# A vision transformer block with attention and a mixture of experts on one core: first expert's weights split earlier, second buffer for the one-hot rows, another order of work, 26 idle products before the first expert

**Trace summary.** One profiled execution on the slowest core, in us unless ns is written; L12 is line 12 of the kernel. 1 busy time (PEld: TensorE's weight loads), 2 busy tenths in 40 slices (PEclk: granted clock), 3 DMA queues, 4 the chain that ended last, 5 costly groups with the idle time before them and its releaser, 6 DMA issues. The chain is left out here.

```text
span 306.7 us, 8393 instructions
## 1 busy us (share of the span) xinstructions
PE 263.9 (86%) x2851; PEld 236.6 (77%) x2851; DVE 165.2 (54%) x491; ACT 148.8 (49%) x361; POOL 158.3 (52%) x237
## 2 busy tenths in 40 slices
PE   4589999999979998999611999998999989999930
PEld 3578988988958887887510899997999989999920
DVE  1598877475665865567591343444444444444410
ACT  1273667566634566776231535555545445455500
POOL 3354543535667755475872066445645465446641
PEclk9999999999999999999965799999999999999995
DMA  6977999999990010000123267878888878898862
GB/s 181 396 274 251 367 353 307 375 358 362 362 312 20 16 44 30 19 26 5 54 70 112 105 189 207 257 221 216 238 247 210 251 172 247 240 272 227 242 148 24
DMA packets 28652, 61.38 MB, mean 200 GB/s; under 512 B 2576, under 2 KB 20624, under 8 KB 28496
## 3 DMA queue, kind: packets, MB, share of 16 engines
q1 hardware_dynamic: 23152, 55.95, 54.6%
q0 software_dynamic: 5472, 5.08, 10.5%
HBM read 37.93 MB, written 23.08 MB: 199 GB/s over the span
## 5 line engine op out<-in xcount | busy, mean ns | idle before, releaser
L728 POOL DMA_INDIRECT out<-cx_t,to_row x32 | 60.2, 1880 | 66.3 <-issue 26.4
L1930 PE MATMUL score_ps<-w_s,cx_t 128*128 128x192 f32 x384 | 66.1, 328 | 0.0
L1930 PEld LDWEIGHTS score_ps<-w_s,cx_t 128*128 128x128 f32 x384 | 62.2, 190 | 0.0
L821 ACT CAST w_s<-stage 128x768 f16<-128x768 f32 x34 | 28.2, 830 | 56.7 <-DMA stage<-in_w 47.8
L1214 DVE TENSOR_TENSOR w_s<-stage,w_s 128x1536 f16<-128x1536 f32 x17 | 29.9, 1759 | 33.9 <-ACT w_s L821 33.9
L1536 PE MATMUL fill_ps<-cx_t,w_s 128*128 128x256 f16 x320 | 39.0, 279 | 1.0 <-DVE cx_t L1490 1.0
L1536 PEld LDWEIGHTS fill_ps<-cx_t,w_s 128*128 128x128 f16 x320 | 31.9, 100 | 6.2 <-issue 1.2
L1536 PE MATMUL fill_ps<-xn,wqkv 128*128 128x216 f16 (+2 forms) x360 | 34.3, 246 | 0.7 <-ACT xn L766 0.6
L1033 ACT ACTIVATE cx_t<-fill_ps,w_s 128x256 f32<-128x256 f32 x64 | 27.0, 476 | 13.3 <-PE fill_ps L1536 13.3
L1536 PEld LDWEIGHTS fill_ps<-xn,wqkv 128*128 128x128 f16 x360 | 29.1, 97 | 2.4 <-ACT xn L766 0.8
L1525 PE MATMUL tok_ps<-tokw,patch 128*128 128x192 f32 x108 | 21.5, 353 | 7.6 <-DMA tokw<-in_tok_w 4.4
(11 more groups left out here) (116 smaller groups left out, 446.4 us busy)
## 6 DMA issues: line engine op xcount, KB each, us to landing
z_slots<-blank SPq DMA_DIRECT2D x10, 1672.0 KB, 19.2
stage<-in_w SPq DMA_DIRECT2D x18, 768.0 KB, 6.5
w_s<-in_w SPq DMA_DIRECT2D x18, 579.0 KB, 4.8
cx_t<-z_slots SPq DMA_DIRECT2D x18, 209.0 KB, 3.0
patch<-in_patches SPq DMA_DIRECT2D x8, 384.0 KB, 8.1
stage<-in_w_qkv SPq DMA_DIRECT2D x6, 256.0 KB, 7.3
b2all<-in_b SPq DMA_DIRECT2D x1, 1536.0 KB, 19.0
out<-base_row SPq DMA_DIRECT2D x9, 96.0 KB, 1.9
```

Source lines behind the costliest of these rows:

```text
L728: pool.indirect_dma_start(out, bass.IndirectOffsetOnAxis(ap=to_row[:, buf, t:t + 1], axis=0), y[:, buf, t, :], None, compute_op=ALU.add).t ...
L821: return act.copy(w1_s[:, buf, 0, c, :], w1_stage[:, buf, c * F:(c + 1) * F])
L1930: mm = pe.matmul(score_ps[:, t, 0:D], hid[:, buf, k, t * P:(t + 1) * P], w2_s[:, buf, k * D:(k + 1) * D], start=k == 0, stop=k == FK - 1)
```

**Timings so far.**

| what | before |
|---|---|
| time, median of 3 | 308.41 us (307.42 to 309.73) |
| time of the profiled execution | 308.46 us |
| its span | 306.7 us |
| busy: TensorE, weight loads, VectorE, ScalarE, GpSimd | 86%, 77%, 54%, 49%, 52% |
| mean granted TensorE clock | 0.958 of full speed |
| last output projection (tile 8) on TensorE | 147.88 to 150.10 us |
| logits of tile 8 on TensorE, start | 154.01 us |
| product for the counts on TensorE | 156.84 us |
| last scatter of a row, issue / landing | 162.09 / 164.45 us |
| load of the first slots ends, turns on TensorE begin | 167.2 us |
| first expert's first product | 168.99 us |

**Computes.**

```python
h = layernorm(patchify(x) @ tok_W.T + tok_b)                 # 1152 x 768 by 768 x 192
xn = layernorm(layernorm(h)) * gamma + beta
q, k, v = split(xn @ w_qkv.T)                                # 192 x 2304
h = h + softmax(q @ k.T / 8) @ v @ w_out.T + b_out           # in each image and head
z = layernorm(h)
probs = softmax(z @ wr.T)                                    # 16 experts
gate = sum(one_hot(top2(probs)) * top_p)
y[e] = gelu(z @ w1[e].T + b1[e]) @ w2[e].T + b2[e]           # 192 -> 768 -> 192
out = h + z + sum over e of gate[e] * y[e]
```

**Patch.**

1. The first expert's high parts (`high(0, 0, 0)` and `high(0, 1, 0)` on ScalarE) and its low part (`low(0, 0)` on VectorE) are made within attention. Before, the second high part came after the last router step on ScalarE, and the low part after `slots(tile[8])` on VectorE.
2. `eqs` and `onehot` have two copies, used by turns by the parity of the tile. The waits in `mark` go back by one tile more.
3. The steps of SyncE, GpSimd, ScalarE, VectorE and TensorE stand in another order, with the same work. On TensorE `project(tile[7])` now stands ahead of `turn_z(tile[6])` and of both `attend(group[10], ...)`, and `ranks(tile[7])` ahead of `turn_z(tile[8])`. On VectorE `split_late(tile[8])` stands ahead of `choose(tile[8])` instead of behind `gates(tile[8])`, and `norm_late(tile[8])` behind `mark(tile[7])`.
4. After the product for the counts TensorE does 26 products of 512 columns of the f16 identity into `ctx_ps`, which nothing reads.

```diff
-        eqs = sb("eqs", [P, TOPK])
+        eqs = sb("eqs", [P, 2, TOPK])
-        onehot = sb("onehot", [P, TOPK, EXPERTS])
+        onehot = sb("onehot", [P, 2, TOPK, EXPERTS])
...
@@ ScalarE
             exp(group[4], 1)
+            high(0, 0, 0).then_inc(w1_high, 1)
...
             exp(group[6], 0)
+            high(0, 1, 0).then_inc(w1_high, 1)
...
             turn_z(tile[8])
+            split_late(tile[8])
             router_exp(tile[8])
-            split_late(tile[8])
-            high(0, 1, 0).then_inc(w1_high, 1)
             act.preload_act_table(ACT.Gelu)
...
@@ VectorE, mark
-                if due(d.no):
-                    dve.wait_ge(slot_f_ready, d.no)
-                dve.tensor_scalar(eqs[0:n, :], top_i[0:n, 0:TOPK], float(QS), None, ALU.mult).then_inc(eqs_ready, 1)
+                if due(d.no - 1):
+                    dve.wait_ge(slot_f_ready, d.no - 1)
+                dve.tensor_scalar(eqs[0:n, d.par, :], top_i[0:n, 0:TOPK], float(QS), None, ALU.mult).then_inc(eqs_ready, 1)
...
@@ VectorE, end of the order
             sums(group[8], 1)
+            low(0, 0)
             scores_less_max(group[9], 0)
...
             choose(tile[7])
+            mark(tile[7])
             norm_late(tile[8])
-            mark(tile[7])
+            ranks(tile[7])
             gates(tile[7])
-            ranks(tile[7])
             slots(tile[7])
+            split_late(tile[8])
             choose(tile[8])
             mark(tile[8])
             gates(tile[8])
-            split_late(tile[8])
             ranks(tile[8])
             slots(tile[8])
-            low(0, 0)
...
@@ TensorE, end of the order (after)
             turn_prob(group[10], 0)
             pe.wait_ge(h2_ready, 7)
             project(tile[7])
             pe.wait_ge(zt_ready, 6)
             turn_z(tile[6])
             attend(group[10], 0, 57)
             turn_prob(group[10], 1)
             pe.wait_ge(h2_ready, 8)
             logits(tile[6])
             attend(group[10], 1, 58)
...
             ranks(tile[6])
...
             turn_z(tile[7])
...
             project(tile[8])
...
             logits(tile[7])
...
             ranks(tile[7])
...
             turn_z(tile[8])
...
             logits(tile[8])
...
@@ TensorE, between the counts and the first expert
+            for _ in range(26):
+                pe.matmul(ctx_ps[:, :], ident16[:, :], ident16[:, :].unsqueeze(1).to_broadcast([P, 4, P]),
+                          start=True, stop=True)
 
             pe.sem_inc(hid_done, HID0)
             pe.wait_ge(most_ready, 1)
```

More of the change, by code:

```diff
@@ L449, in _ @@
             clear_round(3, 1)
-            store_base(tile[0])
             sp.wait_ge(fill_done, 27)
             clear_round(4, 0)
-            sp.wait_ge(fill_done, 29)
+            sp.wait_ge(fill_done, 28)
             clear_round(4, 1)
+            store_base(tile[0])
             store_base(tile[1])
@@ L622, in _ @@
             embed_scale(tile[6])
+            name_tokens(tile[1])
             normalise(group[2], 0)
+            carry(tile[5])
             normalise(group[2], 1)
-            carry(tile[5])
+            norm_scale(tile[6])
+            normalise(group[3], 0)
+            carry(tile[6])
             residual_scale(tile[0])
             norm_z(tile[0])
-            norm_scale(tile[6])
-            normalise(group[3], 0)
-            base(tile[0])
             normalise(group[3], 1)
-            split_z(tile[0])
             residual_scale(tile[1])
@@ L635, in _ @@
             normalise(group[4], 0)
+            base(tile[0])
+            base(tile[1])
+            split_z(tile[0])
             split_z(tile[1])
@@ L642, in _ @@
             normalise(group[5], 0)
-            name_tokens(tile[2])
-            base(tile[1])
+            send(tile[0], 1)
             scatter(tile[1])
-            split_z(tile[2])
             send(tile[1], 1)
@@ L649, in _ @@
             base(tile[2])
-            carry(tile[6])
             residual_scale(tile[3])
             norm_z(tile[3])
-            name_tokens(tile[3])
+            normalise(group[6], 0)
             embed_scale(tile[7])
-            normalise(group[6], 0)
+            name_tokens(tile[2])
             norm_scale(tile[7])
+            split_z(tile[2])
+            scatter(tile[2])
             residual_scale(tile[4])
             norm_z(tile[4])
-            carry(tile[7])
-            normalise(group[6], 1)
@@ L661, in _ @@
[L661 to L666, removed]
+            base(tile[3])
+            embed_scale(tile[8])
+            name_tokens(tile[3])
+            normalise(group[6], 1)
+            norm_scale(tile[8])
+            split_z(tile[3])
+            carry(tile[7])
             send(tile[2], 1)
             name_tokens(tile[4])
+            normalise(group[7], 0)
@@ L669, in _ @@
+            split_z(tile[4])
+            base(tile[4])
+            normalise(group[7], 1)
+            normalise(group[8], 0)
             scatter(tile[3])
-            split_z(tile[4])
             send(tile[3], 1)
[L672 to L675, removed]
             scatter(tile[4])
             normalise(group[8], 1)
-            send(tile[4], 1)
-            normalise(group[9], 0)
             residual_scale(tile[5])
@@ L681, in _ @@
             norm_z(tile[5])
-            split_z(tile[5])
+            normalise(group[9], 0)
+            name_tokens(tile[5])
             base(tile[5])
             normalise(group[9], 1)
+            split_z(tile[5])
+            send(tile[4], 1)
+            scatter(tile[5])
+            name_tokens(tile[6])
+            carry(tile[8])
+            normalise(group[10], 0)
             residual_scale(tile[6])
             norm_z(tile[6])
-            normalise(group[10], 0)
-            carry(tile[8])
@@ L689, in _ @@
-            name_tokens(tile[6])
             normalise(group[10], 1)
-            scatter(tile[5])
-            base(tile[6])
             send(tile[5], 1)
-            split_z(tile[6])
+            name_tokens(tile[7])
             residual_scale(tile[7])
             norm_z(tile[7])
+            base(tile[6])
+            split_z(tile[6])
+            base(tile[7])
             scatter(tile[6])
             residual_scale(tile[8])
-            name_tokens(tile[7])
             send(tile[6], 1)
@@ L701, in _ @@
             split_z(tile[7])
-            base(tile[7])
+            base(tile[8])
+            scatter(tile[7])
             name_tokens(tile[8])
-            scatter(tile[7])
-            base(tile[8])
             send(tile[7], 1)
@@ L918, in _ @@
-            exp(group[4], 0)
-            read_pair(28, span[3], 0)
+            read_ctx(group[2], 0)
+            read_values(26, group[4], 0)
+            read_ctx(group[2], 1)
+            exp(group[3], 1)
+            turn_prob(group[3], 0)
+            turn_z(tile[0])
+            exp(group[4], 0)
+            turn_xn(tile[5])
+            read_values(27, group[4], 1)
+            split_xf(tile[6])
+            turn_prob(group[3], 1)
+            read_ctx(group[3], 0)
+            read_pair(28, span[3], 0)
@@ L920, in _ @@
+            router_exp(tile[0])
+            read_pair(29, span[3], 1)
             turn_z(tile[1])
-            read_pair(29, span[3], 1)
+            read_pair(30, span[3], 2)
+            exp(group[4], 1)
+            high(0, 0, 0).then_inc(w1_high, 1)
             read_ctx(group[3], 1)
-            read_pair(30, span[3], 2)
             router_exp(tile[1])
+            turn_xn(tile[6])
+            turn_prob(group[4], 0)
             read_pair(31, span[3], 3)
-            exp(group[4], 1)
+            exp(group[5], 0)
@@ L939, in _ @@
             turn_prob(group[5], 0)
+            exp(group[6], 0)
+            high(0, 1, 0).then_inc(w1_high, 1)
+            read_ctx(group[5], 0)
             turn_prob(group[5], 1)
[L941 to L945, removed]
+            turn_z(tile[3])
             read_values(36, group[6], 0)
-            turn_z(tile[3])
             read_values(37, group[6], 1)
             router_exp(tile[3])
+            read_ctx(group[5], 1)
@@ L950, in _ @@
+            exp(group[6], 1)
+            read_values(38, group[7], 0)
             turn_prob(group[6], 0)
             split_xf(tile[7])
-            turn_z(tile[4])
-            read_values(38, group[7], 0)
+            read_ctx(group[6], 0)
+            turn_xn(tile[7])
             read_values(39, group[7], 1)
-            turn_xn(tile[7])
             read_pair(40, span[4], 0)
             read_pair(41, span[4], 1)
-            read_ctx(group[6], 0)
+            turn_z(tile[4])
             read_pair(42, span[4], 2)
-            turn_prob(group[6], 1)
@@ L961, in _ @@
[L961 to L965, removed]
+            read_pair(43, span[4], 3)
+            read_pair(44, span[4], 4)
+            exp(group[7], 0)
+            split_xf(tile[8])
+            read_pair(45, span[4], 5)
+            turn_prob(group[6], 1)
             read_values(46, group[8], 0)
+            read_values(47, group[8], 1)
```

(120 more changed lines are left out.)

330 lines of the change are left out of this document (148 added, 182 removed).

**Effect.** The kernel now needs 0.85% more time.

| what | before | after |
|---|---|---|
| time, median of 20 executions each | 308.60 us (306.01 to 309.73) | 312.62 us (307.90 to 315.43) |
| ratio after / before | | 1.0085 (95% interval 1.0050 to 1.0119) |
| profiled execution, its span | 308.46 us, 306.7 us | 310.56 us, 308.8 us |
| last output projection on TensorE | 147.88 to 150.10 us | 151.01 to 154.80 us |
| first slots' turns / first expert's first product | 167.23 / 168.99 us | 170.72 / 172.47 us |

The change made the kernel slower, by 0.85%. The ratio leaves out the slowest executions of after, so the two medians lie further apart (4.0 us, 1.3%) than it says.

The account below looks back on a forecast made before the run. TensorE bounds the kernel up to 150 us, a router, scatter and slot-load chain until 169 us, then the experts. 308.4 - 0.8 - 1.7 - 0.5 = 305.4, rounded up to 305.6 us for added attention work; range 302.8 to 308.4.

Parts of the forecast that it names:

- 0.8 us in attention: Attention on TensorE: with only 3.2 us open in 50 us, the new order with the same products wins little, 0.8 us.
- 1.7 us of clock for the first expert: First expert on TensorE: idle products bring the full clock back ahead of it, so it runs at full clock; 1.7 us won.
- 0.5 us in the router's chain: Tile 7's projection ahead of the last attention steps and tile 8's split ahead of its choice shorten the chain by 0.5 us.
- The prediction's way to slower: Clock stays low through the idle products, turns held up 1 us, new 2 us attention gaps: 311 us; slower by over 1% 0.06.
- The forecast of the products themselves: On TensorE the 26 idle products begin near 156.8 us at half clock, clock returns after 3 us, they end near 164 us.
- Moving the first expert's split and the two copies of the one-hot rows: Split was off the chain: moving it wins nothing, puts about 1.8 us on VectorE; the copies free no step using their order.

**Why the prediction was wrong.**

The prediction was 305.6 us (range 302.8 to 308.4 us); measured were 312.6 us by the median and a ratio of 1.0085 (1.0050 to 1.0119). It added up three gains, 0.8 us in attention, 1.7 us of clock for the first expert and 0.5 us in the router's chain, and gave the new order no cost. One cost that it did not have, a late store, is larger than the three gains together, and two of the three gains did not come.

**The main cause** is one store on SyncE. The change put the store of tile 0's base rows (96 KB) behind the last two of ten stores of blank rows (1672 KB each) in the same DMA queue. It landed at 96.5 us instead of 84.5 us; GpSimd waited 6.9 us for its buffer, the norm of tile 3 stood behind that wait, and TensorE stood 1.7 us for tile 3. With this store alone put back into the changed kernel the median was 307.20 us, 0.9 us under the kernel before timed with it (ratio 0.9942, 0.9901 to 0.9984), where the changed kernel was 4.0 us above its own. With this store alone moved in the kernel before it was 310.62 us, 2.5 us above (ratio 1.0075, 1.0037 to 1.0114). So it is shown both ways, with two prices: 2.5 us in the old order and 4.9 us in the new one.

**How 1.7 us of waiting can become 5 us.** The stretch from the start of tile 3's projection to that of tile 5 holds the same work in all kernels of the new order:

| kernel | wait of TensorE for tile 3 | clock behind that wait | stretch |
|---|---|---|---|
| changed, store put back | none | full | 35.54 us |
| changed | 1.7 us | full | 38.15 us |
| changed, without idle products | 2.0 us | half, 6 to 7 us | 40.74 us |
| changed, token names of tile 7 later | 3.1 us | half, 6 to 7 us | 41.78 us |
| changed, last projection first | 4.1 us | half, 6 to 7 us | 43.09 us |

The late store costs 2.6 us where the clock holds and 5.2 to 7.6 us where it falls. The clock fell in three of four traces with the late store and the new order, and not in the one with the store back. In the old order the stretch took 38.52 us, and 40.42 us with the store late, at full clock. The profiled execution of the changed kernel was the mild case: 310.56 us, 2.1 us under the median. How many of the other executions had the fall is not shown, but their mean granted clock was 0.953 over 20 executions, against 0.962 over the 12 with the store back. By an estimate from these two numbers that is 5 to 6 us more at half clock in an execution, which fits. The Trainium skill (TensorE: Matmul & The Clock Gate, "HAM oscillation — how this bites in real kernels") says that idle gaps of TensorE within a kernel bring the low clock and that this is paid again at each such gap; two of these traces agree, with 0.52 and 0.56 granted from 99 to 106 us behind gaps of 4.1 and 2.0 us, while behind the gap of 1.7 us the clock held.

**The step that failed first: "the new order, with the same products, can win little in attention; 0.8 us".** It asked only how much of TensorE's idle time could be won, and treated a reordering as bounded on one side. The idle time of 80 to 110 us grew from 2.2 to 3.5 us in the mild case. The prediction's way to slower did name new gaps of 2 us in attention and a time of 311 us, but gave slower by over 1% only 0.06, and it did not look at SyncE's order at all. The row was there to be read: before, the store took 15.5 us to land, and its buffer was needed by GpSimd at 91.80 us, 7.3 us after it landed. A store issued 11.5 us later uses that up. Part of the gain that the step forecast was there once the store was back: TensorE's last product of attention ended at 146.78 us, against 147.26 us before and 148.51 us in the changed kernel.

**The clear gain of 1.7 us from the idle products did not come.** The step was that the idle products bring the full clock back and the first expert then runs at it. The forecast of the products themselves held: put alone into the kernel before, they ran from 156.99 to 164.21 us, and the clock was back at 160 us. What failed is "and the first expert runs at full clock": the clock fell again at about 167 us, ahead of the first expert at 168.90 us, and its 30 products took 5.55 us, against 3.28 us for the second expert in the kernel before. The time did not change (ratio 1.0022, 0.9985 to 1.0059). In no trace did the first expert run at full clock: its 30 products took 4.95, 4.95, 4.95, 5.55 and 6.11 us in the five traces with idle products and 4.72, 4.75 and 6.13 us in the three without. So the forecast gain was in none of them. That the idle products made the first expert slower is not shown either, though two pairs of traces (4.72 and 5.55 us, 4.75 and 6.11 us) look like it; in the time, the changed kernel without them was 5.4 us above the kernel before, with them 4.0 us, with intervals that overlap. The gap behind the idle products was left out of the sum, although the trace before showed that the clock fell again at 155.0 us, some 5 us after TensorE's dense work ended at 150.1 us.

**The chain through router and scatter was to be 0.5 us shorter; it grew longer.** From TensorE's last product of attention to its turns of the first slots it took 19.97 us before (147.26 to 167.23), 22.21 us in the changed kernel (148.51 to 170.72) and 21.23 us with the store put back (146.78 to 168.01). In the changed kernel `turn_z(tile[7])` stands ahead of the last projection and waits 1.7 us for GpSimd, which waited 1.68 us for a scatter before it wrote tile 7's token names. TensorE was thus nearly idle from 149 to 150.7 us, the clock fell at 151 us, and the projection took 3.79 us instead of 2.22 us. From the last projection's end to the last scatter's issue the new order then was shorter, 10.38 us (154.80 to 165.18) instead of 11.99 us (150.10 to 162.09), but not by enough. With the last projection put ahead of `turn_z(tile[7])` again it took 2.22 us and the whole chain 20.56 us, but the kernel's time, 311.81 us and 3.6 us above the kernel before, cannot be told from that of the changed kernel. So this is a second, smaller loss of 1.3 to 2.2 us: the traces show it, its price in the time is not settled.

**Moving the first expert's split and the two copies of the one-hot rows** were said to win nothing by themselves. Neither was tried alone; no trace shows TensorE waiting for the added `low(0, 0)`, and with the store put back the attention that holds it was not slower than before.

What stays open: where the 0.3% (medians) to 0.6% (ratio) gained with the store put back comes from. In its trace tile 3's projection begins 1.6 us later than before, the way from there to the first expert is 79.40 us instead of 80.18 us, and the loop over the experts takes 1.6 us less, where the kernel before waited twice, 1.7 us in all, for slots and this trace not at all. Nor is it explained why executions vary as they do: they spread over 7.5 us in the changed kernel, but also over 7.4 us with the store put back, so the late store is not what spreads them.

**What to carry to other kernels.**

When an order is changed, follow every queue and not only the compute engines: a small store behind large ones in one DMA queue lands late (here 16.0 us after its issue, instead of under 2 us), and what waits for its buffer is the next writer, on another engine. Price a reordering on both sides, and let a row say how much time lies between the landing of a transfer and the first who needs its buffer (here 7.3 us, against a delay of 12.0 us). Count the gap between idle products and the work that they are for: 7 us of them that ended 4.7 us ahead of the first expert brought no gain in the time, and in the trace where they ended 2.4 us ahead of it, with only six short turns between, the clock still fell 0.5 us after it began. Idle products that reach all the way up to the work were not tried. And compare more than one trace with and without: the first expert's 30 products varied from 4.72 to 6.13 us without any idle products.

**What the runs showed of the hardware.**

- A store of 96 KB took 15.3 to 16.0 us from issue to landing behind stores of 1672 KB in SyncE's queue, and 1.6 to 1.9 us when nothing large was ahead of it. The Trainium skill (DMA: Bandwidth & Descriptors, "Queues, rings and completion order") says that a DMA engine takes up descriptors in the order of the ring; the late landing agrees with that.
- The granted clock fell at 151.0 us in the changed kernel, about 2 us after TensorE's work grew thin, against some 5 us in the kernel before. In attention it fell behind waits of 2.0, 3.1 and 4.1 us and held behind one of 1.7 us, and it was low for 6 to 7 us there although TensorE was busy again at once.
- After half clock it came back 3.0 us after the first expert began in the kernel before, and 5.9 us after it in the same kernel with the store moved; both have no idle products and the same order on TensorE. The Trainium skill (TensorE: Matmul & The Clock Gate, "What's actually happening") says that the point of the transition to the full clock varies from run to run, and gives half a microsecond either way; these traces agree that it varies, and the 2.9 us between these two are more than that.
